# Layer norm in the first stage of a fused adaptive-norm, routed-FFN kernel: variance by two 512-column products, reciprocal on VectorE, group 0 ordered ahead of group 1

**Profiler page.** The page is one execution under the profiler, slowest core; times in us unless marked ns, Lnnn a source line. Parts: engine busy times, 40 slices in busy tenths (PEclk is TensorE's granted clock), DMA queues, the critical chain, the costliest instruction groups (busy, mean ns, idle before and its releaser), DMA issues.

```text
span 964.4 us, 16076 instructions
## 1 busy us (share of the span) xinstructions
PE 913.5 (95%) x6037; PEld 829.5 (86%) x6037; DVE 534.6 (55%) x929; ACT 490.0 (51%) x797; POOL 234.5 (24%) x135
## 2 busy tenths in 40 slices
PE   6999998999999999999999999982999999999995
PEld 3778776888888888889999999981899999999995
DVE  4754446322232234225467667655677777777772
ACT  4533234322242223225455555532788888888882
POOL 2010003030010000001112333323144444444443
PEclk9799999899999999999999999995899999999998
DMA  7210003979223002004455655404788888888873
GB/s 252 63 54 1 1 1 125 267 177 268 63 88 130 0 1 88 0 0 137 151 165 182 197 176 183 135 34 158 230 231 234 235 229 233 232 230 230 232 177 33
DMA packets 55552, 135.60 MB, mean 141 GB/s; under 512 B 8680, under 2 KB 25832, under 8 KB 55502
## 3 DMA queue, kind: packets, MB, share of 16 engines
q1 hardware_dynamic: 43150, 107.48, 36.6%
q0 software_dynamic: 12352, 27.43, 12.8%
HBM read 105.10 MB, written 29.79 MB: 140 GB/s over the span
## 4 chain that ended last, share of the span: by engine, by line
PE 90%; DVE 4%; DMA 2%; ACT 2%; issue 1%; POOL 0%; POOLq 0%; SPq 0%; DVEq 0%; ACTq 0%
PE bank L1145 28%; PE bank L1147 27%; PE bank L1146 27%; PE bank L1509 1%; PE bank L1446 1%; PE bank L1184 1%; DMA routed_x<-rows,small 1%; PE bank L1274 1%; PE bank L1355 1%; DMA big<-routed_x 1%; PE bank L1192 1%; PE bank L1212 1%; PE bank L1427 1%; DVE big L862 0%; DMA big<-in_xT 0%
## 5 line engine op out<-in xcount | busy, mean ns | idle before, releaser
L1145 PE MATMUL bank<-act_hi,w_hi 128*128 128x256 f32 (+2 forms) x912 | 293.6, 322 | 3.2 <-DVE act_lo L983 1.4
L1147 PE MATMUL bank<-act_hi,w_lo 128*128 128x256 f32 (+2 forms) x912 | 287.2, 315 | 0.0
L1146 PE MATMUL bank<-act_lo,w_hi 128*128 128x256 f32 (+2 forms) x912 | 287.1, 315 | 0.0
L624 DVE SCALAR_TENSOR_TENSOR h_lo<-bank,h_hi 128x512 fp32r<-128x512 f32 x192 | 132.3, 691 | 275.5 <-ACT h_hi L368 275.4
L368 ACT ACTIVATE h_hi<-bank 128x512 fp32r<-128x512 f32 x192 | 114.5, 598 | 328.4 <-PE bank L1147 267.4
L1145 PEld LDWEIGHTS bank<-act_hi,w_hi 128*128 128x128 f32 x912 | 175.3, 192 | 15.9 <-DVE act_lo L983 1.8
L1146 PEld LDWEIGHTS bank<-act_lo,w_hi 128*128 128x128 f32 x912 | 175.6, 193 | 10.1
L1147 PEld LDWEIGHTS bank<-act_hi,w_lo 128*128 128x128 f32 x912 | 175.2, 192 | 10.5
L1145 PE MATMUL bank<-h_hi,w_hi 128*128 128x512 f32 (+1 forms) x512 | 179.3, 350 | 2.7 <-DVE h_lo L624 2.7
L1146 PE MATMUL bank<-h_lo,w_hi 128*128 128x512 f32 (+1 forms) x512 | 172.9, 338 | 0.0
L1147 PE MATMUL bank<-h_hi,w_lo 128*128 128x512 f32 (+1 forms) x512 | 172.8, 337 | 0.0
(11 more groups left out here) (161 smaller groups left out, 946.9 us busy)
## 6 DMA issues: line engine op xcount, KB each, us to landing
raw<-in_w_moe SPq DMA_DIRECT2D x92, 512.0 KB, 4.8
raw<-in_w_ex SPq DMA_DIRECT2D x64, 512.0 KB, 4.0
routed_x<-rows POOLq DMA_DIRECT2D x2, 8385.0 KB, 43.3
raw<-in_w_sh SPq DMA_DIRECT2D x12, 512.0 KB, 4.1
big<-routed_x SPq DMA_DIRECT2D x23, 258.0 KB, 3.9
big<-in_moe_b SPq DMA_DIRECT2D x23, 128.0 KB, 5.4
big<-in_cond_w SPq DMA_DIRECT2D x8, 260.0 KB, 4.0
big<-in_xT SPq DMA_DIRECT2D x4, 512.0 KB, 5.0
```

The lines of the kernel that those rows point to most:

```text
L624: dve.scalar_tensor_tensor(h_lo[:, u % RING, :], bank[u % RING][:, :], 0.0, h_hi[:, u % RING, :].bitcast(F32), ALU.max, ALU.subtract).then ...
L1145: pe.matmul(out, a_hi, b_hi, start=start, stop=False, skip_group_check=True)
L1146: pe.matmul(out, a_hi, b_lo, start=False, stop=False, skip_group_check=True)
L1147: return pe.matmul(out, a_lo, b_hi, start=False, stop=stop, skip_group_check=True)
```

**Timings so far.**

| what | value |
|---|---|
| time, median of 3 runs | 967.88 us (966.87 to 968.12) |
| the profiled execution: its own time, its span | 966.21 us, 964.4 us |
| TensorE matmul, busy | 913.5 us (95%) |
| VectorE, ScalarE, GpSimd, busy | 534.6 us, 490.0 us, 234.5 us |
| chain that ended last, by engine | PE 90%, DVE 4%, DMA 2%, ACT 2%, issue 1% |
| 12 to 30 us: TensorE busy, granted clock | 15.82 of 18.00 us, 0.91 |
| 30 to 50 us: TensorE busy, granted clock | 18.70 of 20.00 us, 0.83 |
| 50 to 60 us: TensorE busy, granted clock | 9.33 of 10.00 us, 1.00 |
| 100 to 150 us: TensorE busy, granted clock | 49.32 of 50.00 us, 1.00 |

**Task.**

```python
# first layer: adapter with a profile's weights, layer norm, then a block-sparse FFN
z = relu(einsum('bsh,bhk->bsk', hidden, Wd) + bd)
y = hidden + einsum('bsk,bkh->bsh', z, Wu) + bu
mu = mean(y, axis=-1); var = mean(square(y - mu), axis=-1)
xn = (y - mu) * rsqrt(var + EPS) * g + b
prob = softmax(xn @ router_w.T + router_b)          # 16 blocks of 64 columns
_, idx = top_k(prob, 4)                             # only 4 blocks are kept
h = relu(where(mask, xn @ w1 + b1, 0)); x = x + (h @ w2 + b2)
# second layer: 3 shared and 2 of 4 typed FFNs mixed by a gate, then 8 experts, top 2
...
```

**Change tried.** The variance is summed by two products of 512 columns with the matrix of 1/256, which leave it in all 128 partitions. ScalarE takes the root of variance plus epsilon over 128 x 512, VectorE the reciprocal of that, and the multiplication reads it from there; the matmuls of `prep_scale` are gone. At the start group 0 goes through its norm and its router ahead of group 1, whose variance, norm, router and blocks go between the first steps of the FFN loop. Group 2 is prepared one step `t` later; router and blocks of groups 2 and 3 come two half steps earlier in their sequence.

```diff
+        spread_of = [square[:, i, 0, :] for i in range(2)]
-        PREPARED_FROM = {2: 3, 3: 13}
+        PREPARED_FROM = {2: 4, 3: 13}
 # ScalarE
             def squares(g):
                 if g >= 2:
-                    act.wait_ge(var_ready, g - 1)
+                    act.wait_ge(normed_done, DC * (g - 1))
             def deviation(g):
-                act.wait_ge(inv_done, g + 1)
-                act.activation(rstd[:, g % 2, :], rstd[:, g % 2, :], ACT.Sqrt).then_inc(rstd_done, 1)
+                act.wait_ge(var_ready, g + 1)
+                act.activation(spread_of[g % 2], prep_banks(g)[0][:, :], ACT.Sqrt, bias=ln_eps).then_inc(root_done, 1)
...
             neck(1)
+            act.wait_ge(eps_set, 1)
+            deviation(0)
             mask_part(2)
-            deviation(0)
+            split_hi(0, 0, 0)
+            normed(0)
+            split_hi(0, 0, 2)
+            split_hi(0, 0, 1)
             x_high(2)
             cond_w_high(2)
-            split_hi(0, 0, 0)
-            normed(0)
+            blocks_off(0)
             squares(1)
-            split_hi(0, 0, 2)
-            deviation(1)
-            blocks_off(0)
-            split_hi(0, 0, 1)
-            normed(1)
             split_hi(0, 0, 3)
...
-                    if t == 3:
+                    if t == 0:
+                        deviation(1)
+                    if t == 1:
+                        normed(1)
+                    if t == 4:
                         blocks_off(1)
 # VectorE
+            dve.memset(ln_eps, LN_EPS).then_inc(eps_set, 1)
-            def inverse(g):
-                A = prep_banks(g)[0]
-                dve.wait_ge(var_ready, g + 1)
-                link(dve.tensor_scalar(rstd[:, g % 2, :], A[:, 0:GT], LN_EPS, None, ALU.add))
-                dve.reciprocal(rstd[:, g % 2, :], rstd[:, g % 2, :]).then_inc(inv_done, 1)
             def normed(g):
-                B = prep_banks(g)[1]
-                dve.wait_ge(rstd_ready, g + 1)
+                spread = spread_of[g % 2]
+                dve.wait_ge(root_done, g + 1)
+                dve.reciprocal(spread, spread).then_inc(inv_done, 1)
+                dve.wait_ge(inv_done, g + 1)
                 for c in range(DC):
-                    dve.tensor_tensor(Y[:, c, cols(g)], Y[:, c, cols(g)], B[:, :], ALU.mult).then_inc(normed_done, 1)
+                    dve.tensor_tensor(Y[:, c, cols(g)], Y[:, c, cols(g)], spread, ALU.mult).then_inc(normed_done, 1)
...
             neck_low(1)
-            inverse(0)
-            x_low(2)
+            normed(0)
             conditioned(1)
-            normed(0)
+            normed_low(0)
+            split_lo(0, 0, 0)
+            dve.wait_ge(root_set, 2)
+            top_blocks(0)
             centred(1)
-            split_lo(0, 0, 0)
-            normed_low(0)
-            dve.wait_ge(root_set, 2)
-            inverse(1)
-            top_blocks(0)
-            cond_w_low(2)
             split_lo(0, 0, 2)
-            normed(1)
-            split_lo(0, 0, 1)
...
-                if t == 5:
-                    inverse(g)
...
                     if t == 0:
+                        x_low(2)
+                    if t == 1:
+                        normed(1)
+                    if t == 2:
+                        cond_w_low(2)
+                        split_lo(0, 0, 1)
+                    if t == 3:
                         top_blocks(1)
 # TensorE
             def prep_var(g):
-                for i in range(GT):
-                    for c in range(DC):
-                        last = pe.matmul(A[:, i:i + 1], square[:, g % 2, c, i * P:(i + 1) * P], con[:, C_MEAN:C_MEAN + 1],
-                                         start=(c == 0), stop=(c == DC - 1))
+                for c in range(DC):
+                    last = pe.matmul(A[:, :], mean_w, square[:, g % 2, c, :], start=(c == 0), stop=(c == DC - 1))
-            def prep_scale(g):
...
             def prep_router(g):
+                pe.wait_ge(root_done, g + 1)
...
-                if h == 13:
-                    prep_scale(g)
-                if h == 17:
+                if h == 15:
                     prep_router(g)
-                if h == 21:
+                if h == 19:
                     prep_off(g)
...
             prep_y(1)
-            prep_scale(0)
-            prep_mean(1)
             prep_router(0)
-            prep_var(1)
+            prep_mean(1)
...
             l0_up(0, 0)
+            l0_up(0, 1)
             prep_off(0)
-            prep_scale(1)
-            l0_up(0, 1)
-            prep_router(1)
+            l0_up(0, 2)
...
-                    if g or u >= 2:
+                    if g or u >= 3:
                         l0_up(g, u)
                     l0_mask(g, u)
-                    if h == 6:
+                    if h == 0:
+                        prep_var(1)
+                    if h == 4:
+                        prep_router(1)
+                    if h == 8:
                         prep_off(1)
```

More of the change, by code:

```diff
@@ L168, in program @@
         mean_ready, dev_done, sq_done, var_ready = sem("mean_ready"), sem("dev_done"), sem("sq_done"), sem("var_ready")
-        inv_done, rstd_done, rstd_ready = sem("inv_done"), sem("rstd_done"), sem("rstd_ready")
+        eps_set, inv_done, root_done = sem("eps_set"), sem("inv_done"), sem("root_done")
         normed_done, xn_act, xn_dve, xn_hi_done, xn_lo_done = (sem(n) for n in (
@@ L242, in program @@
         gl, gl_m, gate = take(4), take(1), take(4)
-        rstd, l0_max = take(2, GT), take(GT)
+        l0_max, ln_eps = take(GT), take(1)
         b1r = take(XT, FC)
```

**Estimate beforehand.** TensorE, busy 95% of the span, was taken to bound the kernel; some 3 us lost at the start and 1 us in groups 2 and 3 made 4 us, so 972 us, 8 times in 10 between 965.5 and 979.

**Outcome.** The edit cost 2.5% of the run time.

The changed kernel takes 991.78 us (median of 4 runs, 989.88 to 993.51) against 967.55 us before, measured beside it: a ratio of 1.0254, 95% interval 1.0234 to 1.0274. It is slower by 24.2 us; 972 us had been forecast, and the range ended at 979. The profiled execution took 989.88 us, its span is 988.1 us.

A forecast was written before the change was run, and what follows sets the result against it.

The forecast's parts named there:

- TensorE's savings: Norm preparation on TensorE: spread matmuls vanish, 0.89 us per late group and 1.31 us for group 1; variance level, 1.68 against 1.72 us.
- The 1.9 us: Groups 2 and 3, prepared inside the first FFN layer: matmul time saved on TensorE, beside about 0.7 us less waiting for block_x.
- The price of the reciprocal: VectorE, ahead of each norm multiplication on the path to the router: 2.55 us estimated for 512 columns, where 0.18 us stood.
- the rival in which the reciprocal goes at the pace of the norm's multiplication: Reciprocal 0.64 us; start gains 0.8 us, later groups 1.5 us, kernel 965.6 us; chance of faster 0.18.
- the start, laid out "all at the high clock", 3 us later: First 60 us: TensorE waits for group 1's norm from about 41.7 to 48.4 us; same work done some 3 us later.
- a risk of up to 6 us: A lower clock after the new gap at the start, or a reciprocal of 4 us, would cost up to 6 us beyond the sum.
- Groups 2 and 3, "1 us lost": Inside the first FFN layer: matmul and block_x savings against routers waiting about 2.6 and 1.0 us longer, 1 us lost.

**Why the prediction was wrong.**

The direction was right, the size was not: 4 us forecast, 24.2 us measured.

**The main cause.** VectorE's reciprocal of 128x512 took 3.34 us where 0.18 us of narrow reciprocal had stood, on the path to all four routers, so TensorE waited 17.2 us ahead of them; and TensorE, having idled, ran at half clock behind the waits. The runs split it. With the reciprocal replaced by a cheap operation of its shape (the norm then multiplies by the root and not by its inverse) the kernel took 973.9 us, with the waits filled with products of zeros 979.6 us, with both 969.0 us, against 991.8. So with the waits filled the reciprocal costs some 10 us (979.6 - 969.0 is 10.6; measured against the kernel before, which ran 0.7 us faster beside the kernel with both, it is 9.9). The low clock costs 12.2 us with the reciprocal (991.8 - 979.6) and 4 to 5 us without it (973.9 - 969.0 is 4.9). 1.9 us are left over the kernel before. Some slow matmuls stay in both filled kernels, so the split is not exact.

**TensorE's savings** (the spread matmuls vanish, the variance stays level) held: no spread matmuls in the trace, 1.72 us for each variance in the loop. The 1.9 us that the prediction counted for groups 2 and 3 is a little over its rows, which give 1.7 (2 x 0.89 saved, 2 x 0.04 added).

**The price of the reciprocal.** The prediction drew 4.7 ns a column from reciprocals of one and four columns, 2.55 us for 512. It took 3.34 us, 6.2 ns a column over the 164 ns of one column: 0.8 us short, four times. The direction of the estimate was right, and the rival in which the reciprocal goes at the pace of the norm's multiplication, 0.64 us, is out: 3.34 us is about five times that. A multiplication by a constant on the same tile took 419 ns, an eighth. The Trainium skill, page "VectorE: DVE Perf Modes", section "First, the fixed hardware budget", says that a reciprocal runs as an iterated divide with a repeat count of 8. The trace agrees that it is far dearer than a multiplication; how much dearer depends on which multiplication is set beside it, so the runs do not show the count.

**The step that failed: the start, laid out "all at the high clock", 3 us later.** It came 11.9 us later. The order of events was as laid out: TensorE ran out of work behind group 1's variance and waited for root, reciprocal, multiplication and affine, 7.4 us where 6.7 were laid out. What the sum left out is the half clock behind each wait. TensorE waited 4.25 us ahead of group 0's router already; that router took 3.12 us and the mean behind it 3.60 us, against 1.93 and 1.81 with the waits filled. Behind the wait of 7.4 us the granted clock was 0.50 from 50 to 60 us, the router took 3.57 us instead of 1.93, and 512-column matmuls 0.43 us instead of 0.23 up to 62 us. The profile before had shown both levels in that stretch (a clock of 0.83 between 30 and 50 us). The prediction named a low clock, or a reciprocal of 4 us, as a risk of up to 6 us, and left it out of the sum.

With the waits filled the start came 7.1 us later than before, so at least 4.9 of the 8.9 us missed there are the low clock. The other 4 us are about the sum of three smaller terms, as an estimate: the reciprocal's 0.8 us, twice; a VectorE operation moved in front of the second reciprocal (`x_low(2)`), which took 2.37 us on the path and not 1.23, as GpSimd worked from 44.17 to 46.52 us; and about 1.6 us of slow matmuls that the filling left behind group 1's router. No run moved `x_low(2)` away. With the cheap operation and filled waits the start came 0.8 us earlier than before.

**Groups 2 and 3, "1 us lost".** They lost 10.9 us, and 4.7 us with the waits filled, so 6.2 us are the low clock here too. The two waits were 3.4 and 2.1 us where 2.6 and 1.0 were forecast. Behind each, matmuls ran at half clock: routers of 3.57 and 2.62 us, then 0.43 us a matmul for about 3 and 5 us. And one wait of 1.4 us was not seen: the adapter of group 3 needs banks that group 2's choice of blocks still reads. In the new order VectorE makes that choice one step later, while the adapter keeps its place. With the old norm in the new order the wait was 1.3 us, with the cheap operation and filled waits 1.2 us, and with the new norm in the old order there was none: it comes with the order, not with the reciprocal.

**The share of the order.** In the old order the new norm took 977.2 us (9.4 us lost), and with the old norm the new order took 978.6 us (10.8 us lost). The order is therefore no bystander: it moves group 1's norm into the loop, where TensorE has three up products and then nothing but that norm to wait for. With the cheap operation in the new order 6.1 us were lost, and with filled waits too 1.9, so there most of the loss was low clock. The order with the old norm and filled waits was not tried, so how its 10.8 us divide stays open. Nor is it settled where the last 1 us, behind the first FFN, comes from.

**What to carry to other kernels.**

Price an operation by its columns before widening it: the 128x4 reciprocal took 0.18 us, and 128x512 put 3.3 us on the path. When a layout of a change leaves TensorE gaps like the four here (2.1 to 7.4 us), count the matmuls behind each gap at half clock in the sum itself and not as a risk. And where a gap can't be closed, products of zeros in it are worth trying: here they gave back 12.2 of 24.2 us.

**What the runs showed of the hardware.**

In the changed kernel TensorE waited 2.1 us ahead of group 3's router. Up to the end of that wait the granted clock was 1.00 (137.0 to 143.3 us), behind it 0.57 (143.3 to 151.3 us): most of that stretch was at the lower level, 1.2 instead of 2.4 GHz, with 0.43 us for a 512-column matmul where 0.23 had stood before the wait. With products of zeros in the waits all four routers ran at 1.93 us, at the high clock. But with the cheap operation in the reciprocal's place and filled waits, matmuls of 0.43 us also followed group 2's router, ahead of which TensorE hardly waited, so the wait alone does not tell when the clock falls. The Trainium skill, page "TensorE: Matmul & The Clock Gate", section "What's actually happening", says that the throttled state is the default and activity releases it. The filled waits agree for groups 0, 2 and 3; behind group 1's router matmuls of 0.43 us came back for some 3 us in spite of them.

VectorE's subtraction of 128x1024 with both operands in SBUF took 2.46 us when it started at 45.14 us, during a GpSimd subtraction that ended at 46.52 us; alone it took 1.23 us. It ended 1.08 us behind GpSimd's end, as if it had waited for it. With the cheap operation, with filled waits and with both, the same pair met in the same way, and the subtraction took 2.46 to 2.47 us. The Trainium skill, page "SBUF — State Buffer", section "SBUF: two separate sides", describes an exclusive lock on a port pair that the two engines share; these collisions fit it.

The two instructions in the timeline of the changed kernel (start us, us, engine, line, operation, idle before):

```profile
44.17 2.35 POOL L1043 TENSOR_TENSOR w_lo<-raw,w_hi 128x1024 fp32r<-128x1024 f32 x1 [24.81 <-ACT w_hi L363]
...
45.14 2.46 DVE L638 TENSOR_TENSOR act_lo<-big,act_hi 128x1024 fp32r<-128x1024 f32 x1
```
